# Gathers with static index columns, paired place loads, segment maxima in two steps, and transposes on TensorE in a graph kernel

### Which function is being tuned?

```python
agg = segment_sum(x[src], dst, n)                      # layers 0 and 1, then divided by the degree
...
e = sum(q[dst] * k[src], axis=-1) / sqrt(32)           # layer 2, twice, per head
m = segment_max(e, dst)
a = exp(e - m[dst]); z = segment_sum(a, dst)
agg = segment_sum(v[src] * (a / (z[dst] + 1e-9))[:, :, None], dst)
...
src = concatenate([edges[:, 1], edges[:, 0]])          # layer 3
dst = concatenate([edges[:, 0], edges[:, 1]])
neighbor_sums = segment_sum(verts_w1[src], dst)
```

### What does the change do?

- The gathers are no longer in a loop: each names its column of the index table itself, where before a batch's columns were copied to a small buffer and waited for.
- VectorE loads the accumulator places of two pairs at a time, every second pair.
- The aggregations' products of odd pairs go to a second PSUM region, in the bank of the last, short count piece; that piece is counted and merged in another place in the batch.
- The segment maxima work on 64 rows (8 pairs x 8 heads) of 128 edges: the maxima at both ends of each row are found, a short chain over the 8 pairs joins them, and two scans of 128 finish. Masks for it are computed once and stored.
- The neighbour sum loads the transposed blocks untransposed; ScalarE casts them, TensorE turns them in pieces of four, and VectorE adds each piece.

```diff
+                dve.wait_ge(bias_copied, c + 1)
+                fresh, to_first, to_last = masks[0:m, c, 0:P + 1], masks[0:m, c, P + 1:2 * P + 1], masks[0:m, c, 2 * P + 1:ROW]
+                dve.memset(masks[0:m, c, 0:1], 0.0)
+                dve.memset(masks[0:m, c, P:P + 1], 0.0)
+                done(dve.tensor_copy(masks[0:m, c, 1:P], bias_rows[0:m, c, 1:P]))
+                dve.tensor_tensor_scan(to_last[:, ::-1], fresh[:, 1:P + 1][:, ::-1], fresh[:, 1:P + 1][:, ::-1], 0.0,
+                                       ALU.min, ALU.min)
+                done(dve.tensor_tensor_scan(to_first, fresh[:, 0:P], fresh[:, 0:P], 0.0, ALU.min, ALU.min))
+                dve.tensor_copy(links[0:m, c, 0:1], bias_rows[0:m, c, 0:1])
+                done(dve.tensor_copy(links[0:m, c, 1:2], to_first[:, P - 1:P]))
+                dve.sem_inc(masks_ready, 1)
...
-            def step(i, slot):
-                if not isinstance(i, int) or i >= SLOTS:
+            for i in range(NBATCH):
+                slot = i % SLOTS
+                if i >= SLOTS:
                     pool.wait_ge(part_done, (i - SLOTS + 1) * G)
-                pool.tensor_copy(t.index[:, slot, :], t.src_i[:, bass.ds(i * G, G)]).then_inc(index_copied, 1)
-                pool.wait_ge(index_copied, i + 1)
-                pool.sem_inc(index_taken, 1)
                 for j in range(G):
+                    k = i * G + j
                     pool.indirect_dma_start(t.rows[:, slot, j, 0:width], None, table,
-                                            bass.IndirectOffsetOnAxis(t.index[:, slot, j:j + 1], 0)
+                                            bass.IndirectOffsetOnAxis(t.src_i[:, k:k + 1], 0)
                                             ).then_inc(gathered[slot], 16)
-            over_batches(pool, step)
...
                     if j % HG == 0:
                         pe.wait_ge(onehot_ready, 2 * i + j // HG + 1)
-                    if in_loop(i) or k >= 1:
+                    two_back(pe, added, k)
+                    if j == G - 1:
+                        pe.wait_ge(merged, (i + 1) * len(ON_DVE))
+                    pe.matmul(part(j), onehot[:, j // HG, j % HG, :], t.rows[:, slot, j, 0:cols],
+                              start=True, stop=True, skip_group_check=True).then_inc(part_done, 1)
+                    if j < 5:
+                        count(i, slot, j)
+                    if j == G - 2:
                         pe.wait_ge(added, k)
-                    pe.matmul(part, onehot[:, j // HG, j % HG, :], t.rows[:, slot, j, 0:cols],
-                              start=True, stop=True, skip_group_check=True).then_inc(part_done, 1)
-                    if j < NC:
-                        count(i, slot, j)
+                        count(i, slot, SHARED)
+                        count(i, slot, 5)
...
-            def add(k, at):
+            def add(k, j, at):
                 dve.wait_ge(part_done, k + 1)
                 acc = t.acc[:, bass.ds(at, cols)]
                 if not isinstance(k, int) or k >= 1:
                     dve.wait_ge(added, k)
-                dve.tensor_tensor(acc, part, acc, ALU.add).then_inc(added, 1)
+                dve.tensor_tensor(acc, part(j), acc, ALU.add).then_inc(added, 1)
...
-                    if not isinstance(k, int) or k >= 1:
-                        at = place(k - 1)
-                        add(k - 1, at)
+                    if not isinstance(k, int) or k >= 2:
+                        if j % 2 == 0:
+                            at_pair = [place(k - 2), place(k - 1)]
+                        add(k - 2, j, at_pair[j % 2])
                     if j <= TILES and (in_loop(i) or i < NBATCH - 1):
                         find_ends(i + 1, (slot + 1) % SLOTS, j)
-                    if j == 2 and (in_loop(i) or i >= 1):
-                        merge(i - 1, (slot - 1) % SLOTS, 6)
                     if j == 3:
                         merge(i, slot, 1)
                     if j == 5:
                         merge(i, slot, 3)
+                    if j == 7:
+                        merge(i, slot, SHARED)
...
-                sp.dma_start(fresh[:, slot % 2, 0:G * P],
-                             d.bias[bass.ds(i * G * P, G * P)].partition_broadcast(H)
+                sp.dma_start(masks[:, slot % 2, :], d.masks[bass.ds(i * G, G), :, :].rearrange("k h n -> (k h) n")
+                             ).then_inc(fresh_loaded[slot % 2], 16)
+                sp.dma_start(links[:, slot % 2, 0:2 * G], d.links[bass.ds(i * 2 * G, 2 * G)].partition_broadcast(H)
                              ).then_inc(fresh_loaded[slot % 2], 16)
...
-            def turn_scores(b, par, half):
-                pe.wait_ge(score_ready, b * (G // 2) + (half + 1) * (HG // 2))
-                if in_loop(b) or 2 * b + half >= 1:
-                    pe.wait_ge(run_max_ready, 2 * b + half)
-                for j in range(HG):
-                    col = (half * HG + j) * H
-                    mm = pe.transpose(score_bank[0:H, j * P:(j + 1) * P], scores[:, par, col:col + H], t.ident[:, :])
-                mm.then_inc(score_turned, 1)
+            def turn_scores(b, par):
+                pe.wait_ge(score_ready, (b + 1) * (G // 2))
+                if in_loop(b) or b >= 1:
+                    pe.wait_ge(seg_max_ready, b)
+                pe.sem_inc(waited, 1)
+                pe.transpose(score_rows, scores[:, par, :], t.ident[:, :]).then_inc(score_turned, 1)
+
+            def turn_ends(b):
+                pe.wait_ge(laid_out_ready, b + 1)
+                pe.sem_inc(waited, 1)
+                pe.matmul(end_rows, own_head[:, :], laid_out[:, :, :].rearrange("p j t -> p (j t)"),
+                          start=True, stop=True).then_inc(ends_turned, 1)
+
+            def turn_limits(b):
+                pe.wait_ge(full_ready, b + 1)
+                pe.matmul(limit_rows, head_own[:, :, :].rearrange("p j h -> p (j h)"), full_max[:, :],
+                          start=True, stop=True).then_inc(limits_turned, 1)
 
             def turn_max(b, par):
                 pe.wait_ge(seg_max_ready, b + 1)
@@ -1361,11 +1414,9 @@
                 if in_loop(b) or b >= 2:
                     pe.wait_ge(rescaled, b - 1)
                 pe.sem_inc(waited, 1)
-                for j in range(G):
-                    mm = pe.transpose(max_cols[:, j * H:(j + 1) * H], seg_max[:, j * P:(j + 1) * P],
-                                      t.ident[0:H, 0:H])
+                mm = pe.transpose(max_cols, seg_max, t.ident[0:GH, 0:GH])
...
-            half = G * P // 2
-
-            def first_scan(b, par):
-
-                dve.wait_ge(fresh_loaded[par], (b - par) * 8 + 16)
-                dve.wait_ge(score_turned, 2 * b + 1)
+            def own(rows):
+                return own_pair[:, :].unsqueeze(2).to_broadcast([GH, G, 2])
+
+            def find_ends(b, par):
+
+                dve.wait_ge(fresh_loaded[par], (b - par) * 16 + 32)
+                dve.wait_ge(score_turned, b + 1)
+                dve.sem_inc(ends_waited, 1)
+                first, last = masks[:, par, P + 1:2 * P + 1], masks[:, par, 2 * P + 1:ROW]
+                dve.tensor_tensor_reduce(unused, score_rows, first, 1.0, -BIG, ALU.add, ALU.max, ends[:, 0:1]
+                                         ).then_inc(ends_found, 1)
+                dve.tensor_tensor_reduce(unused_2, score_rows, last, 1.0, -BIG, ALU.add, ALU.max, ends[:, 1:2]
+                                         ).then_inc(ends_found, 1)
+                dve.wait_ge(ends_found, 2 * (b + 1))
+                if in_loop(b) or b >= 1:
+                    dve.wait_ge(ends_turned, b)
+                dve.tensor_tensor(laid_out[:, :, :], own(2), ends[:, :].unsqueeze(1).to_broadcast([GH, G, 2]),
+                                  ALU.mult).then_inc(laid_out_ready, 1)
+
+            def chain(b, par):
+
+                dve.wait_ge(ends_turned, b + 1)
                 if in_loop(b) or b >= 1:
                     dve.wait_ge(max_turned, b)
-                    dve.wait_ge(seg_max_ready, b)
-                start = run_max[:, 1 - par, G * P - 1:G * P] if in_loop(b) or b >= 1 else -BIG
-                dve.tensor_tensor_scan(run_max[:, par, 0:half], fresh[:, par, 0:half], score_bank[0:H, :], start,
-                                       ALU.add, ALU.max).then_inc(run_max_ready, 1)
+                    dve.wait_ge(chain_ready, b)
+                start = chain_max[:, 1 - par, 2 * G - 1:2 * G] if in_loop(b) or b >= 1 else -BIG
+                dve.tensor_tensor_scan(chain_max[:, par, :], links[:, par, 0:2 * G], end_rows, start,
+                                       ALU.add, ALU.max).then_inc(chain_ready, 1)
+                dve.wait_ge(chain_ready, b + 1)
+                if in_loop(b) or b >= 1:
+                    dve.wait_ge(limits_turned, b)
+                dve.tensor_tensor_scan(full_max[:, ::-1], links[:, par, 1:2 * G + 1][:, ::-1], chain_max[:, par, ::-1],
```

(187 more changed lines are left out.)

40 lines of the change are left out of this document (27 added, 13 removed).

### Where does the old version spend its time?

One profiled execution on the slowest core, in us unless ns is written; L12 is line 12 of the kernel. 1 busy time (PEld: TensorE's weight loads), 2 busy tenths in 40 slices (PEclk: granted clock), 3 DMA queues, 4 the chain that ended last, 5 costly groups with the idle time before them and its releaser, 6 DMA issues. The chain is left out here.

```text
span 4216.3 us, 77285 instructions
## 1 busy us (share of the span) xinstructions
PE 3373.9 (80%) x15062; PEld 2137.3 (51%) x15063; DVE 3101.6 (74%) x6431; ACT 1710.1 (41%) x4220; POOL 1859.1 (44%) x1890
## 2 busy tenths in 40 slices
PE   3999998688888972887888878688888878769797
PEld 2555554344444451755555555465555545449744
DVE  4777776776666637299999999739999999862366
ACT  0677776366666632333333332133333333223201
POOL 1777775377666500255555553025555555300000
PEclk8999999899999996899889898698888898869999
DMA  1444444244444401355444443044444444300294
GB/s 50 154 152 155 158 157 141 72 154 150 143 143 143 138 26 39 113 140 136 128 134 132 126 137 89 18 130 135 132 129 131 131 132 129 87 25 18 58 286 106
DMA packets 244750, 501.57 MB, mean 119 GB/s; under 512 B 113793, under 2 KB 140630, under 8 KB 244502
## 3 DMA queue, kind: packets, MB, share of 16 engines
q0 software_dynamic: 106496, 330.67, 28.8%
q1 hardware_dynamic: 134496, 165.40, 11.6%
q10 hardware_dynamic: 3510, 3.20, 0.2%
HBM read 368.55 MB, written 110.11 MB: 114 GB/s over the span
## 5 line engine op out<-in xcount | busy, mean ns | idle before, releaser
L1322 POOL DMA_INDIRECT rows<-dram_kv,index x832 | 913.4, 1098 | 319.1 <-issue 234.4
L627 PE MATMUL bank<-src_onehot_a,dst_onehot_a 128*128 128x512 fp8e4 (+1 forms) x3640 | 840.8, 362 | 0.0
L1381 PE MATMUL bank<-rows,edge_node 128*128 128x264 f32 x1664 | 631.9, 467 | 129.0 <-DVE acc L1548 128.2
L639 PE MATMUL bank<-rows,onehot_a 128*128 128x257 f32 (+1 forms) x1664 | 542.6, 408 | 153.6 <-DVE acc L733 127.4
L733 DVE TENSOR_TENSOR acc<-bank,acc 128x257 f32 (+1 forms) x832 | 352.7, 424 | 424.5 <-PE bank L639 384.4
L1345 PE MATMUL bank<-queries,node_edge 128*128 x1664 | 613.1, 456 | 48.5 <-DVE s L1466 12.2
L603 POOL DMA_INDIRECT rows<-in_x,index x416 | 450.6, 1083 | 159.4 <-issue 116.2
L627 PEld LDWEIGHTS bank<-src_onehot_a,dst_onehot_a 128*128 128x128 bf16 x3640 | 348.2, 99 | 339.5 <-issue 21.2
L603 POOL DMA_INDIRECT rows<-dram_x,index x416 | 432.3, 1039 | 159.2 <-issue 116.5
L639 PEld LDWEIGHTS bank<-rows,onehot_a 128*128 128x128 f32 x1664 | 289.6, 193 | 342.7 <-DVE acc L733 242.6
L1345 PEld LDWEIGHTS bank<-queries,node_edge 128*128 128x128 f32 x1664 | 315.7, 218 | 242.9 <-issue 218.4
(11 more groups left out here) (254 smaller groups left out, 4591.2 us busy)
## 6 DMA issues: line engine op xcount, KB each, us to landing
dram_edge_counts<-row_counts SPq DMA_DIRECT2D x104, 800.0 KB
rows<-dram_edge_counts SPq DMA_DIRECT2D x25, 800.0 KB, 4.7
rows<-dram_kv,index POOLq DMA_INDIRECT x832
dram_kv<-kv_out SPq DMA_DIRECT2D x50, 260.0 KB, 2.0
rows<-in_x,index POOLq DMA_INDIRECT x416
rows<-dram_x,index POOLq DMA_INDIRECT x416
dram_x<-x SPq DMA_DIRECT2D x50, 128.0 KB, 1.7
fresh<-dram_segment_bias SPq DMA_DIRECT2D x104, 32.0 KB
```

The costliest lines, as they stand in the source:

```text
L627: mm = pe.matmul(counts(c), dst_onehot[:, ring, n, :], src_onehot[:, ring, n, :].bitcast(F8)[:, edges(c)], start=c in ON_DVE and n == 0, s ...
L639: pe.matmul(part, onehot[:, j // HG, j % HG, :], t.rows[:, slot, j, 0:cols], start=True, stop=True, skip_group_check=True).then_inc(part_d ...
L1322: pool.indirect_dma_start(t.rows[:, slot, j, :], None, d.kv, bass.IndirectOffsetOnAxis(t.index[:, slot, j:j + 1], 0)).then_inc(gathered[sl ...
L1381: pe.matmul(t.ps[3 + j % 2][:, 0:W], onehot[:, slot, j, :], t.rows[:, slot, j, 0:W], start=True, stop=True).then_inc(part_done, 1)
```

### What were the times without the change?

| what | before |
|---|---|
| median of 3 runs (lowest to highest) | 4216.77 us (4213.64 to 4222.16) |
| profiled execution: time, span | 4218.31 us, 4216.3 us |
| busy share: TensorE, VectorE, ScalarE, GpSimd | 80%, 74%, 41%, 44% |
| mean granted TensorE clock | 0.901 |
| 93 to 725 us (first aggregation): busy TensorE, VectorE, GpSimd | 568.80, 447.30, 460.88 us |
| 805 to 1480 us (second aggregation): the same | 585.36, 445.00, 443.67 us |
| 1760 to 2560 us (part of the first attention layer): the same | 634.35, 733.83, 437.19 us |
| 3990 to 4120 us (most of the neighbour sum): the same; DMA share | 114.03, 73.63, 0.00 us; 1.09 |

### What did the forecast say?

It took GpSimd to bound the aggregations, VectorE attention, DMA the neighbour sum. Savings of 60 + 65 + 187 less losses of 100 and 10 made 202 us, giving 4012 us, range 3900 to 4110 us.

### Faster or slower?

The kernel now needs 6.0% more time.

The changed kernel takes 4470.44 us (median; 4468.35 to 4472.5) against 4218.57 us: ratio 1.0598, 95% interval 1.058 to 1.0616. It is 252 us slower where some 205 us less were forecast.

What follows compares the result with a forecast made beforehand.

Steps and rivals of the forecast that it cites:

- The segment maxima: In attention, where VectorE binds: new maxima take 3.0 us per batch against 4.80 us for three scans, saving 187 us.
- the exchanges with TensorE hide: In attention: condition for the 187 us saving, that exchanges with TensorE hide behind the additions between them.
- the way to a slower kernel: Three new exchanges per batch eat attention's gain, aggregations gain only 60 us, neighbour sum loses 150 us: 4317 us; slower 0.05.
- The aggregations: GpSimd paces the batches; gathers written out save 60 us in the first and 65 us in the second, if TensorE keeps up.
- The neighbour sum: TensorE also turns 25 squares per block: 10 us per block instead of DMA-paced 6.1 us, a loss of 100 us.
- The masks: Computed at the kernel's start; a guessed loss of 10 us.

### Why was the prediction wrong, point by point?

**The main cause: loads of places in pairs.** The accumulator's place is a value that VectorE's own queue must load into a register before an addition. The prediction gave this part of the change no term at all: that is its first step that failed. Loaded one at a time, a load of 0.7 us ran while VectorE was still at work on what stood ahead of it. Two in a row take 1.4 us, the multiplication ahead of them in attention 0.69 us, and 0.77 us of VectorE's time stand bare, four times in a batch, in a stage that VectorE binds. Put alone into the kernel before, in attention only, the pairs cost 244 us (4461.41 us). Taken out of the changed kernel they gave back 183 us (4287.11 us): 130 us in attention and 60 us in the second aggregation, less 7 us in the first. In a profile it shows as idle time of the engine that waits for nothing, right before the operation that follows a load.

**The segment maxima: the operations were sized well, the stage was not.** The prediction put the new operations at 3.0 us a batch for 4.80 us, and from that a gain of 187 us. They measure 2.54 us. But even with places loaded singly the attention layers gained only 12 and 28 us. The step that failed is the one that took busy time saved for time saved: the long scans had also covered the loads behind them. In the stretch from 1900 to 2600 us VectorE's busy time per batch fell from 15.5 us in the kernel before (659.15 us over 42.5 batches) to 13.6 us with places loaded singly (583.87 us over 43), while its idle time rose from 1.0 to 2.7 us. Of the 2.7 us, 1.1 us stand before the score sums, right behind a load, and 0.5 us are a wait before the rescaling once a round, which only the first of the two layers has. That wait, 24.1 us in the layer, is what parts 12 from 28: when VectorE's loop in the aggregations was written out besides, it was gone from attention too (3.6 us), and the layers took 815.7 and 812.1 us, 27 and 32 us less than before. Why it comes and goes was not tried. The condition that the prediction did name, that the exchanges with TensorE hide, held: of VectorE's waits for TensorE in that stretch, 26.2 us in ten pieces stand ahead of the multiplications, and none of weight ahead of an operation of the maxima. So the way to a slower kernel that the prediction described (stalling exchanges, half the gain in the aggregations, 150 us lost in the neighbour sum) is not the one that came, and its 4317 us are 153 us short.

**The aggregations: GpSimd was not what held them.** The prediction took the gathers' unbroken sequence, with a copy of 0.2 us and 0.81 us of waiting for it, as the pace, and counted 125 us. With the gathers alone written out in the kernel before, the time fell by 9 us (4207.78 us), and GpSimd waited 45.2 us for TensorE in the first aggregation where it had waited 0.9 us. There TensorE and VectorE alternate on one product region, and each waited for the other (152.5 and 175.2 us); relieving GpSimd only moved its wait. In the changed kernel, with a second region, the aggregations still lost 20 and 28 us. By the timeline the pair of loads behind the merge stands in that path: an addition waits 1.68 us for it, and TensorE 1.13 us for the addition. Taking the pairs out gave 60 us in the second aggregation; in the first it gave nothing, for the reason that follows.

**What hid the aggregations' gain: the turn of VectorE's loop.** The prediction did not ask why the second aggregation took 52 us longer than the first with the same work. In the kernel before, VectorE pauses 3.4 to 4.1 us there once in a round of four batches, after the jump at the end of its loop, and not in the first; in the changed kernel it pauses 5.3 to 5.6 us, again in the second only; with places loaded singly also in the first, 4.7 to 5.1 us, and so that stage took 648.9 us for 641.9 us. Written out, with nothing else changed, the second aggregation fell by 57 us to 617.1 us, against 618.6 us for the first. With places loaded singly and that loop written out, the changed kernel's aggregations take 573.6 and 573.3 us, 45 and 44 us less than the 618.6 and 617.1 us: so the gathers and the second region (with the count piece that moved for it) together are worth some 45 us in each aggregation, about 70% of the 60 and 65 us foreseen, but only once the pairs of loads and the loop's turn no longer hold VectorE. How the 45 us divide between them was not measured. The Trainium skill ("Runtime: NRT & Kernel Launch", Instruction fetch mechanics) says that a taken branch whose target has left the instruction buffer makes the engine fetch it before it goes on. The trace of the kernel before agrees: a queue that loads instructions carried 61 packets in the second aggregation and 10 in the first, each of the ten jumps with a pause (2.8 to 3.5 us to the next instruction) has one of them and those without a pause (0.4 us) have none, and with the loop written out the pauses end. Why one loop has the pause and the other not was not tried.

**The neighbour sum: right, and 13 us too small.** The prediction expected 10 us a block for 6.1 us, and 100 us. A block takes 9.9 us, as TensorE turns 25 squares beside its products, and from the first to the last product the stage grew by 100.7 us. What had no term is the start: the first block is turned before any product, and the first product comes 12.2 us later after the first load than it did. Together the stage grew by 112.9 us. With the transposing DMA put back into the changed kernel the time fell by 110 us (4360.88 us).

**The masks**, which are computed ahead of the first gather, were guessed at 10 us; that gather begins 4.2 us later (96.8 us for 92.6 us).

**The sum.** The pairs of loads (183 us, as taken out) and the neighbour sum (110 us, as put back) are 293 us of loss where the prediction had 100 us. 252 us were measured, so if the two add, the rest of the change gained some 40 us net; they were not taken out together. The prediction's own sum, 202 us from 4217 us, gives 4015 us and not 4012 us, which changes nothing here.

### What carries over to other kernels?

A register load on an engine's queue is a serial cost (0.7 us each here) that is hidden only while the engine is still at work on what stands ahead of it: spread such loads, one behind each long operation, and count again whenever that operation is made shorter. Time saved on a busy engine is worth only what does not come back as bare queue time, so read the idle time marked "issue" by the line that follows it. Where two stages run the same work at different speeds, look at the turn of the loop, and at the queues that load instructions.

### What did the runs show of the hardware?

- Two loads of a place in a row take 2 x 0.7 us of VectorE's queue; their records show 0.3 us each, the rest is register work around them.
- A jump back in VectorE's queue took 0.4 us to the next instruction in one loop and 2.8 to 3.5 us in another, and VectorE stood for up to 5.6 us with it. In the aggregations of the kernel before, each of the ten slow jumps has a packet on a queue that loads instructions, and the ten fast ones have none. Whether a loop has this pause changed with an edit that did not touch its jump: the first aggregation had none before and none in the changed kernel, and had it when the changed kernel loaded its places singly.
- A wait can carry the wrong name: 1.68 us put down to TensorE were two loads in VectorE's own queue.
